# Contractions of an audio tower padded to 128 rows with zeros, and the first experts' gate moved to one ScalarE function

## The chip, the cores and the metric

The kernel runs on one core of one Trainium2 chip. The metric is the device time of one execution in microseconds. On the core, TensorE (PE, with PEld for its weight loads), VectorE (DVE), ScalarE (ACT), GpSimd (POOL) and SyncE (SP) each run a program of their own, and semaphores tie the programs together.

## The reference

Sixteen audio signals of 40,000 samples become 250 tokens each of C = 192 features. Then come two blocks, each an attention and a mixture of experts, all with a residual and a layer norm before them:

```python
h = tok(x)              # frames, power spectrum, mel, log, DCT, projection
h = h + attn(ln(h))     # 12 heads of 16; softmax over the 100 largest scores of each row
h = h + ffn0(ln(h))     # 8 experts of width 192, the best 2 of them per token
h = h + performer(ln(h))# 12 heads; relu features (64) of q and k, linear attention
h = h + ffn1(ln(h))     # 8 experts of width 128 and 8 of 256, the best 8 of them per token
```

The first experts compute, per expert, with `gu = min(x Wgu + bgu, 7)`:

```python
glu = gate * sigmoid(gate * 1.702)
activated = (max(up, -7) + 1.0) * glu
down = activated @ Wd + bd          # then weighted by the router's softmax over 2
```

The second experts compute `gelu(x w1) w2`, weighted by the router. All experts are computed for all tokens and the weights of those not chosen are zero.

## The kernel before, in words

All tensors are float32. One batch is 250 tokens, kept as two halves of 125 on the partitions (`h`, `xn`, token-major) or as 250 columns with the features on the partitions (`xT`, feature-major, made by TensorE transposes and ScalarE copies). A contraction over the 192 features is two matmuls (`two_k`, L421 to L426), one over 128 rows and one over the remaining 64; where a bias is added through the matmul, the second has 65 rows and row 64 of `xT` or `oT` is one:

```python
KT = [(0, 128), (1, C - 128)]
```

The front end takes the first 72 us. **Attention** (72 to some 1600 us) works in 48 units of four heads, three units a batch. A unit's q and k are projected (L425), copied to `qk` by ScalarE (L823 and next), and multiplied to scores by TensorE, per head and half a matmul over the head's 16 rows at partition 32 s (`a_scores`, L503). VectorE then finds the 100th largest of each row with counts, MAX8 and MATCH_REPLACE8 (L1099 to L1260), with ScalarE passes (L863) for counts and exponentials; TensorE transposes (L523) and multiplies by v with a row of ones (L537). The units run as a software pipeline written out by hand per engine in `periods` (L129): six units, two batches, per turn of the loop. VectorE's L1031 is a one-element memset that carries a wait; L1063 adds the projection to the residual.

**First experts** (1600 to 2300 us, m = 0) and **second experts** (2736 to the end, m = 1) run by batch in `batches` (L100): two batches per loop turn, 12 slots a batch. A slot's up matmuls go to one of three PSUM banks (`m_up`), its down matmuls two slots later (`m_down`, L644). In the first experts a slot is gate and up of 128 hidden columns (L425 on `w_b_g` and `w_b_u`, two K tiles each, so four matmuls), in the second two times 128 columns of `w1`. For the next batch, slot 1 issues the transpose of x, slot 2 the router, slot 6 `comb_transpose` (L610): the router's weights, transposed, are copied by ScalarE (L926), sent by DMA to one row, and GpSimd (`spread`, L396 and next) broadcasts the row to 128 partitions (L397) and in the first experts copies the pieces of it that go with split slots to `cmid` (L404). One slot of the first experts on VectorE before the change is `m0_slot`: L1360 gate with bias and limit, L1367 the product of tanh + 1 and the weighted gate of the slot before, L1371 up, L1377 hidden of the slot before, L1385 gate times the router's weight. The tanh is ScalarE's (L955). In slot 0 the last of these waits for `cmid_set`.

**Performer attention** (2300 to 2736 us) also runs by batch: L710 makes the features of q and L721 those of k from block-diagonal `w_c_bd`, L731 the context (34 columns), L743 the output; q, k and v come from L425.

## Time and profile before

| | us |
|---|---|
| median of 3 runs | 3517.85 (3483.70 to 3550.44) |
| profiled execution | 3520.7 |
| span of its instructions | 3518.6 |
| PE busy | 3252.2 (92%) |
| DVE busy | 2011.4 (57%) |
| ACT busy | 1497.0 (43%) |
| POOL busy | 149.2 (4%) |

The page's slices divide the span into 40 parts of 88 us. The clock line stands at 5 tenths for the whole of attention, between 7 and 9 afterwards. PE busy time includes matmuls that wait for their weights, so a full PE slice doesn't tell that columns are streamed all the time. The share of each engine is an average over the stages, which differ, so the rows below go stage by stage.

### The profile page before, as it was taken

How to read it: one execution, taken by the hardware profiler on the slowest of the kernel's cores; microseconds unless marked ns; L12 is line 12 of the kernel's file. 1: busy time of each engine (PE TensorE's matmuls, PEld its weight loads, DVE VectorE, ACT ScalarE, POOL GpSimd, SP SyncE). 2: the span in 40 equal slices, each digit the busy share in tenths (PEclk: the TensorE clock that was granted, in tenths of full speed). 3: DMA queues.
4: the chain of work that ended last, by engine and by line, in shares of the span. 5: the costliest groups of instructions: out<-in, count | busy, mean ns of one | idle time of the engine just before them, and what ended most of it. 6: DMA issues, size and time to landing. Idle time of an engine off the chain costs nothing.

```text
span 3518.6 us, 42014 instructions
## 1 busy us (share of the span) xinstructions
PE 3252.2 (92%) x11650; PEld 2192.2 (62%) x11650; DVE 2011.4 (57%) x7288; ACT 1497.0 (43%) x4811; POOL 149.2 (4%) x125
## 2 busy tenths in 40 slices
PE   6798998999998998569999999999999899999999
PEld 3366666666665666545555555567777566666666
DVE  3498888988888889933756656722332222222222
ACT  1788888888888888610111111111111122222221
POOL 0000000000000000000101101100000000011100
PEclk7555555555555555555979988977777799999999
DMA  2000000000000000010000000000000000000000
GB/s 95 1 1 1 1 1 1 1 1 1 1 1 1 1 1 1 1 63 1 1 0 1 1 1 1 1 0 0 0 0 0 1 5 5 3 5 5 5 5 7
DMA packets 6175, 19.30 MB, mean 5 GB/s; under 512 B 1798, under 2 KB 4844, under 8 KB 5228
## 3 DMA queue, kind: packets, MB, share of 16 engines
q1 hardware_dynamic: 3120, 13.85, 1.1%
q10 hardware_dynamic: 2848, 3.46, 0.3%
q14 instruction: 171, 1.40, 0.1%
q8 instruction: 36, 0.59, 0.1%
HBM read 13.85 MB, written 3.07 MB: 5 GB/s over the span
## 4 chain that ended last, share of the span: by engine, by line
PE 67%; DVE 15%; ACT 9%; issue 7%; DMA 1%; DVEq 0%; POOL 0%; ACTq 0%; SPq 0%; POOLq 0%
PE bank L425 34%; PE bank L644 13%; ACT late L863 5%; PE bank L503 4%; PE bank L537 3%; PE bank L743 2%; PE bank L710 2%; PE bank L523 2%; PE bank L432 2%; ACT pair L863 1%; PE bank L731 1%; PE bank L721 1%; DVE late L1245 1%; DVE late L1238 1%; DVE late L1099 1%
## 5 line engine op out<-in xcount | busy, mean ns | idle before, releaser
L863 ACT ACTIVATE late<-arena,late 125x250 bf16<-125x250 f32 x1152 | 562.1, 498 | 1.2 <-DVE late L1156 1.2
L1396 DVE TENSOR_TENSOR pair<-pair,arena 128x500 f32<-128x500 f32 x192 | 144.7, 754 | 589.3 <-PE bank L644 575.6
L425 PE MATMUL bank<-xT,late 128*128 128x250 f32 (+1 forms) x1536 | 480.8, 421 | 0.0
L537 PEld LDWEIGHTS bank<-vaug,late 125*125 125x125 f32 x1536 | 335.9, 325 | 191.6 <-ACT late L873 139.0
L537 PE MATMUL bank<-vaug,late 125*125 125x17 f32 x1536 | 353.7, 372 | 82.7 <-ACT late L873 82.5
L503 PE MATMUL bank<-late 16*125 16x251 f32 x768 | 375.0, 656 | 14.9 <-ACT late L823 10.3
L425 PEld LDWEIGHTS bank<-xT,late 128*128 128x128 f32 (+1 forms) x1536 | 240.4, 190 | 192.0 <-issue 191.2
L955 ACT ACTIVATE arena<-arena 128x250 f32<-128x250 f32 x192 | 79.1, 412 | 627.4 <-DVE arena L1360 627.4
L960 ACT ACTIVATE pair<-bank 128x500 f32<-128x500 f32 x192 | 112.7, 587 | 539.6 <-PE bank L425 539.4
L644 PE MATMUL bank<-late,pair 128*125 128x192 f32 x1536 | 305.4, 343 | 0.0
L523 PE MATMUL bank<-w_ident,late 125*125 125x125 f32 x768 | 225.1, 447 | 70.4 <-DVE late L1260 69.8
L644 PEld LDWEIGHTS bank<-late,pair 128*125 128x125 f32 x1536 | 248.1, 190 | 62.1 <-issue 60.2
L425 PE MATMUL bank<-xT,w_b_u 128*128 128x250 f32 (+1 forms) x768 | 284.4, 472 | 0.0
L503 PEld LDWEIGHTS bank<-late 16*125 16x125 f32 x768 | 212.3, 314 | 88.2 <-issue 32.2
L425 PE MATMUL bank<-xT,w_b_g 128*128 128x250 f32 (+1 forms) x768 | 266.6, 449 | 0.0
L1360 DVE TENSOR_SCALAR arena<-bank,w_b_bg 128x250 f32<-128x250 f32 x192 | 91.6, 477 | 295.2 <-PE bank L425 278.0
L523 PEld LDWEIGHTS bank<-w_ident,late 125*125 125x125 f32 x768 | 181.1, 327 | 81.0 <-DVE late L1260 74.6
L863 ACT ACTIVATION_READ_ACCUMULATOR late<-arena,late 125x1 f32 x1152 | 226.2, 196 | 0.0
L425 PE MATMUL bank<-xT,w_a_qk 64*128 64x250 f32 (+1 forms) x384 | 220.4, 702 | 0.7 <-ACT xT L807 0.7
L425 PEld LDWEIGHTS bank<-xT,w_b_u 128*128 128x128 f32 (+1 forms) x768 | 127.0, 207 | 144.3 <-issue 144.3
L644 PE MATMUL bank<-w_b_d,pair 128*125 128x192 f32 x768 | 199.7, 388 | 11.5 <-DVE pair L1377 11.1
L863 ACT ACTIVATE pair<-arena,late 125x250 bf16<-125x250 f32 x384 | 187.6, 492 | 9.2 <-DVE late L1156 9.2
(166 smaller groups left out, 4538.5 us busy)
## 6 DMA issues: line engine op xcount, KB each, us to landing
late<-in_d SPq DMA_DIRECT2D x1, 3072.0 KB, 10.4
out_h<-osb ACTq DMA_DIRECT2D x16, 187.5 KB
late<-in_d SPq DMA_DIRECT2D x1, 2304.0 KB, 15.5
arena<-in_frames SPq DMA_DIRECT2D x1, 1562.5 KB
w_b_g<-in_b_g SPq DMA_DIRECT2D x1, 1536.0 KB
w_b_u<-in_b_u SPq DMA_DIRECT2D x1, 1536.0 KB
w_b_d<-in_b_d SPq DMA_DIRECT2D x1, 1152.0 KB
w_a_qk<-in_a_qk SPq DMA_DIRECT2D x1, 768.0 KB
```

What stands on the lines that cost most here:

```text
L425: ins = pe.matmul(dst, lhs(t, rows), rhs(t, rows), start=t == 0, stop=t == 1)
L432: ins = pe.transpose(dst[0:rows, t * N + half * P:t * N + half * P + P], src[:, half, 128 * t:128 * t + rows], ident[0:P, 0:P])
L503: ins = pe.matmul(bank[2 + s % 2][0:P, half * (N + 1):(half + 1) * (N + 1)], qk[r:r + DH, qk_slot(u), 0, half * P:half * P + P], qk[r:r + ...
L523: ins = pe.transpose(bank[4][0:P, kh * N + half * P:kh * N + half * P + P], p_sb[:, s % 2, half, kh * P:kh * P + P], ident[0:P, 0:P])
L537: ins = pe.matmul(bank[5][0:P, at:at + VW], pT[:, s % 2, kh, half * P:half * P + P], vaug[:, p, kh, UH * g + s, :], start=kh == 0, stop=kh ...
L644: ins = pe.matmul(D[0:P, half * C:(half + 1) * C], hid[:, s % 2, i, half * P:half * P + P], wd, start=(m == 1 and s == 0 and i == 0 and ha ...
L710: ins = pe.matmul(feat_bank(p, u)[:, i * N:(i + 1) * N], bd[0:rows, t, :], qT[0:rows, p, 0, tile, :], start=True, stop=True)
L863: ins = sc.activation(mk[:, n_par(u), t, :] if k == 3 else junk[:, t, :], s_sb[:, ub, t, 0:N], ACT.Sign, bias=thr[:, (n_par(u) + k + 1) % ...
L955: sc.activation(tanh[:, s % 2, :], gate[:, s % 2, :], ACT.Tanh, scale=ALPHA / 2).then_inc(tanh_set, 1)
L960: sc.activation(gl[:, s % 2, :, :].rearrange("p i n -> p (i n)"), bank[1 + s % 3][:, 0:2 * N], ACT.Gelu_apprx_tanh).then_inc(gelu_set, 1)
L1360: dv.tensor_scalar(gate[:, s % 2, :], U[:, 0:N], w["b_bg"][:, s:s + 1], LIMIT, ALU.add, ALU.min).then_inc(gate_set, 1)
L1396: dv.tensor_tensor(hid[:, s % 2, :, :], gl[:, s % 2, :, :], c, ALU.mult).then_inc(hid_set[1], 1)
```

## The change

Every contraction now has 128 rows. `xn` and `o_sb` are 256 wide, with column 192 one and the others above 192 zero, set once at the start, so both transposes give 128 rows and the row of ones comes with them; ScalarE copies both tiles at once (128x500). The packed weights had 256 rows with zeros already; `w_c_qk` is padded per half, `b_bd` and `combT` have zero rows. For the scores, GpSimd fills `qz`, zero except for the head's 32 rows, by four copies a unit (`a_pad`), and the scores wait for `qz_set`. In the first experts ScalarE evaluates gate times sigmoid straight from PSUM, and VectorE's slot has three operations. The factors 2.0 and 0.5 that the tanh form needed are gone. `divide()` multiplies the two halves apart. The core of the diff:

```diff
-KT = [(0, 128), (1, C - 128)]
+CP = 256
+GATE_MAX = LIMIT / (1.0 + float(np.exp(-ALPHA * LIMIT)))
...
+        w["c_qk"] = sb("w_c_qk", [128, 2, 2, CP])
...
-        xn = sb("xn", [P, 2, 2, C])
+        xn = sb("xn", [P, 2, 2, CP])
...
+        qz = own([128, 2, UH, N], late)
...
-        o_sb = sb("o_sb", [P, 2, HEADS, DH])
+        o_sb = sb("o_sb", [P, 2, CP])
...
-        combT = sb("combT", [16, 2, N])
+        combT = sb("combT", [128, 2, N])
...
+            pool.wait_ge(under_set, 1)
+            pool.wait_ge(stat_set[0], B)
+            pool.memset(qz, 0.0).then_inc(pads_set, 1)
+
+            def a_pad(u):
+
+                n = u[3]
+                pool.wait_ge(qk_set, n + 1)
+                ge(pool, s_ps, UH * (n - 1))
...
+                pool.tensor_tensor(carrier[0:1, 1:2], carrier[0:1, 2:3], carrier[0:1, 2:3], ALU.add)
+                for s in range(UH):
+                    r = 32 * s
+                    ins = pool.tensor_copy(qz[r:r + 32, qk_slot(u), s, :], qk[r:r + 32, qk_slot(u), 0, 0:N])
+                ins.then_inc(qz_set, 1)
...
-            def two_k(dst, lhs, rhs, bias=False):
-
-                for t, rows in KT:
-                    rows += bias and t == 1
-                    ins = pe.matmul(dst, lhs(t, rows), rhs(t, rows), start=t == 0, stop=t == 1)
+            def two_k(dst, lhs, rhs):
+
+                for t in (0, 1):
+                    ins = pe.matmul(dst, lhs(t), rhs(t), start=t == 0, stop=t == 1)
                 return ins
...
             def a_scores(u, s):
                 n = u[3]
                 if s == 0:
-                    pe.wait_ge(qk_set, n + 1)
+                    pe.wait_ge(qz_set, n + 1)
...
-                                    qk[r:r + DH, qk_slot(u), 0, half * P:half * P + P],
-                                    qk[r:r + DH, qk_slot(u), 1, :], start=True, stop=True)
+                                    qz[:, qk_slot(u), s, half * P:half * P + P],
+                                    qk[:, qk_slot(u), 1, :], start=True, stop=True)
...
-                sc.copy(xT[:, p, 0, :], bank[0][:, 0:N])
-                sc.copy(xT[0:C - 128, p, 1, :], bank[0][0:C - 128, N:2 * N]).then_inc(xt_set[ph], 1)
+                sc.copy(xT[:, p, :, :].rearrange("q t n -> q (t n)"), bank[0][:, 0:2 * N]).then_inc(xt_set[ph], 1)
...
-                            sc.wait_ge(gate_set, 12 * b + s + 1)
-                            ge(sc, act_set, 12 * b + s - 1)
-                            sc.activation(tanh[:, s % 2, :], gate[:, s % 2, :], ACT.Tanh,
-                                          scale=ALPHA / 2).then_inc(tanh_set, 1)
+                            sc.wait_ge(up_ps[0], 12 * b + s + 1)
+                            ge(sc, gc_set, 12 * b + s - 1)
+                            sc.activation(glu[:, s % 2, :], bank[1 + s % 3][:, 0:N], ACT.Gelu_apprx_sigmoid,
+                                          bias=w["b_bg"][:, s:s + 1]).then_inc(glu_set, 1)
...
-                    U = bank[1 + s % 3]
-                    dv.wait_ge(up_ps[0], n + 1)
                     if s == 0:
-                        dv.wait_ge(bup1_set, 1)
-                    ge(dv, gc_set, n - 1)
-                    dv.tensor_scalar(gate[:, s % 2, :], U[:, 0:N], w["b_bg"][:, s:s + 1], LIMIT,
-                                     ALU.add, ALU.min).then_inc(gate_set, 1)
+                        dv.wait_ge(cmid_set, b + 1)
+                    dv.wait_ge(glu_set, n + 1)
+                    ge(dv, hid_set[0], n - 1)
+                    c = cbcs[0][:, p, s, :] if s < E0 else cmid[:, p, s - E0, :]
+                    dv.scalar_tensor_tensor(gc[:, s % 2, :], glu[:, s % 2, :], GATE_MAX, c,
+                                            ALU.min, ALU.mult).then_inc(gc_set, 1)
                 if was:
...
-                    dv.scalar_tensor_tensor(act[:, sw % 2, :], tanh[:, sw % 2, :], 1.0, gc[:, sw % 2, :],
-                                            ALU.add, ALU.mult).then_inc(act_set, 1)
-                if new:
-                    ge(dv, hid_set[0], n - 1)
-                    dv.tensor_scalar(up[:, s % 2, :], U[:, N:2 * N], bup1[:, s:s + 1], LIMIT + 1.0,
-                                     ALU.add, ALU.min).then_inc(u_set, 1)
...
                     dv.scalar_tensor_tensor(hid[:, sw % 2, 0, :], up[:, sw % 2, :], 1.0 - LIMIT,
-                                            act[:, sw % 2, :], ALU.max, ALU.mult).then_inc(hid_set[0], 1)
+                                            gc[:, sw % 2, :], ALU.max, ALU.mult).then_inc(hid_set[0], 1)
                 if new:
...
-                        dv.wait_ge(cmid_set, b + 1)
-                    c = cbcs[0][:, p, s, :] if s < E0 else cmid[:, p, s - E0, :]
-                    dv.tensor_tensor(gc[:, s % 2, :], gate[:, s % 2, :], c, ALU.mult).then_inc(gc_set, 1)
+                        dv.wait_ge(bup1_set, 1)
+                    dv.wait_ge(up_ps[0], n + 1)
+                    dv.tensor_scalar(up[:, s % 2, :], bank[1 + s % 3][:, N:2 * N], bup1[:, s:s + 1],
+                                     LIMIT + 1.0, ALU.add, ALU.min).then_inc(u_set, 1)
```

ScalarE in the first experts, from slot 7 of one batch to slot 6 of the next (L955 tanh, L806 and L807 the copies of xT, L939 the router's exp, L926 the copy of the transposed weights), before:

```order
L955 ACTIVATE arena<-arena 128x250 x7
L806 COPY xT<-bank 128x250
L807 COPY xT<-bank 64x250
L955 ACTIVATE arena<-arena 128x250 x2
L939 ACTIVATE el<-dl 125x2x8
L955 ACTIVATE arena<-arena 128x250 x3
L926 COPY combT<-bank 8x250
```

The same place now (L985 the gate's function, L837 the copy of xT, L969 exp):

```order
L985 ACTIVATE arena<-bank,w_b_bg 128x250 x7
L837 COPY xT<-bank 128x500
L985 ACTIVATE arena<-bank,w_b_bg 128x250 x2
L969 ACT_TABLE_LOAD
L969 ACTIVATE el<-dl 125x2x8
L985 ACT_TABLE_LOAD
L985 ACTIVATE arena<-bank,w_b_bg 128x250 x3
L956 COPY combT<-bank 8x250
```

Two table loads stand round each exp that were not there, and one copy takes the place of two.

VectorE in the first experts, the normalisation of the next batch (L1052) and the slot behind it, before:

```order
L1052 TENSOR_SCALAR xn<-h,mv,rstd 125x192 x2
L1360 TENSOR_SCALAR arena<-bank,w_b_bg 128x250
L1367 SCALAR_TENSOR_TENSOR arena<-arena 128x250
L1371 TENSOR_SCALAR arena<-bank,bup 128x250
L1377 SCALAR_TENSOR_TENSOR pair<-arena 128x250
L1385 TENSOR_TENSOR arena<-arena 128x250
```

Now (L1389 the gate times the router's weight, L1397 hidden of the slot before, L1403 up):

```order
L1083 TENSOR_SCALAR xn<-h,mv,rstd 125x192 x2
L1389 SCALAR_TENSOR_TENSOR arena<-arena 128x250
L1397 SCALAR_TENSOR_TENSOR pair<-arena 128x250
L1403 TENSOR_SCALAR arena<-bank,bup 128x250
```

The weighted gate, which in slot 0 waits for `cmid`, stood last and stands first.

GpSimd, which had nothing in attention between the memsets of the start and the first broadcast, before:

```order
L388 MEMSET t 125x16
L396 ISA
L396 TENSOR_TENSOR carrier<-carrier 1x1
L397 ISA
L397 ISA arena<-arena 128x2000
```

Now (L405 the zeros of qz, L414 and L417 `a_pad`, once per unit):

```order
L401 MEMSET t 125x16
L405 MEMSET late 128x2000
L414 ISA
L414 TENSOR_TENSOR carrier<-carrier 1x1
L417 COPY late<-late 32x250 x4
L414 TENSOR_TENSOR carrier<-carrier 1x1
L417 COPY late<-late 32x250 x4
```

The four copies of a unit go ahead of its scores, 48 times.

## Rows read from the trace of the kernel before

**Rows 1.** The page: the span, and the granted clock in 40 slices (tenths).

```profile
span 3518.6 us, 42014 instructions
...
PEclk7555555555555555555979988977777799999999
```

**Rows 2.** Busy time by stretch: start:end us, PE, PEld, DVE, ACT, POOL (count), PEclk, DMA.

```profile
72.00:1600.00 1528.00, 1322.40 (x4076) 936.35 (x4076) 1239.70 (x5140) 1163.33 (x4102) 7.03 (x7) 0.50 0.01 4
1600.00:2300.00 700.00, 684.21 (x2464) 406.82 (x2462) 429.08 (x1270) 93.95 (x243) 69.12 (x73) 0.88 0.00 1
2300.00:2736.00 436.00, 426.35 (x1731) 314.16 (x1730) 128.13 (x323) 54.67 (x162) 0.00 (x0) 0.73 0.00 0
2736.00:3518.60 782.60, 770.72 (x3284) 512.91 (x3284) 184.82 (x445) 171.26 (x285) 70.72 (x32) 0.97 0.02 4
400.00:1400.00 1000.00, 913.56 (x2846) 654.24 (x2844) 877.21 (x3631) 833.09 (x2953) 0.00 (x0) 0.50 0.00 1
```

**Rows 3.** Timeline, PE, one slot of second experts: start us, us, operation, count.

```profile
3300.56 1.56 PE L644 MATMUL bank<-late,pair 128*125 128x192 f32 x8
3301.96 2.44 PE L425 MATMUL bank<-xT,late 128*128 128x250 f32 x8
3304.33 0.43 PE L644 MATMUL bank<-late,pair 128*125 128x192 f32 x1
```

**Rows 4.** Timeline of the same slot, PEld: [idle before <-releaser].

```profile
3300.56 1.27 PEld L644 LDWEIGHTS bank<-late,pair 128*125 128x125 f32 x8 [0.32 <-issue]
3301.80 0.35 PEld L425 LDWEIGHTS bank<-xT,late 128*128 128x128 f32 x2
3302.48 0.29 PEld L425 LDWEIGHTS bank<-xT,late 64*128 64x128 f32 x2 [0.32 <-issue]
```

**Rows 5.** Timeline, PE, comb_transpose of a batch in first and second experts.

```profile
1837.88 0.38 PE L610 MATMUL bank<-w_ident,comb 125*8 125x125 f32 x2
...
2974.09 0.38 PE L610 MATMUL bank<-w_ident,comb 125*16 125x125 f32 x2
```

**Rows 6.** Timeline, POOL, what follows the same two comb_transposes.

```profile
1856.78 0.18 POOL L402 TENSOR_TENSOR carrier<-carrier 1x1 f32<-1x1 f32 x1 [7.55 <-issue]
1856.92 2.06 POOL L404 COPY arena<-arena 64x1000 f32<-64x1000 f32 x2
...
2990.35 4.20 POOL L397 PARTITION_BROADCAST arena<-arena  x1 [5.98 <-issue]
```

**Rows 7.** Busy time by stretch: 3.3 us of attention, 10 us of first experts twice.

```profile
529.70:533.00 3.30, 2.72 (x18) 2.12 (x17) 1.86 (x7) 2.14 (x8) 0.00 (x0) 1.00 0.01 5
1770.00:1780.00 10.00, 10.00 (x29) 6.92 (x27) 2.80 (x9) 0.51 (x2) 0.00 (x0) 0.50 0.00 0
1800.00:1810.00 10.00, 10.00 (x39) 5.79 (x38) 7.49 (x19) 1.24 (x3) 2.44 (x2) 1.00 0.00 0
```

**Rows 8.** Timeline, PE, Performer attention: from one L710 run to the next.

```profile
2518.49 5.15 PE L710 MATMUL bank<-arena,w_c_bd 128*128 128x250 f32 x12
...
2539.36 5.09 PE L743 MATMUL bank<-cbd,arena 128*125 128x34 f32 x24
2544.26 4.06 PE L710 MATMUL bank<-arena,w_c_bd 128*128 128x250 f32 x11
```

**Rows 9.** Lines of DVE, 400:1400: busy us, mean ns | idle before, releasers.

```profile
L1031 DVE MEMSET carrier<- 1x1 f32 x140 | 8.3, 59 | 37.0 <-ACT late L863 21.8 <-issue 12.4
...
L1063 DVE TENSOR_TENSOR hb<-h,bank 125x384 f32<-125x384 f32 x12 | 6.7, 554 | 29.9 <-PE bank L425 29.7
```

**Rows 10.** Line of ACT, 1600:3518; and of L1367: durations min/median/max in ns.

```profile
L939 ACT ACT_TABLE_LOAD x16 | 20.5, 1283 | 0.3
...
L1367 DVE SCALAR_TENSOR_TENSOR arena<-arena x178: 402/410/2214, 1639.8 to 2289.8; 128x250 f32<-128x250 f32 x178
```

**Rows 11.** Timeline, PE, attention: the scores of one unit's head pair, and what follows.

```profile
899.46 2.02 PE L503 MATMUL bank<-late 16*125 16x251 f32 x4
901.41 0.81 PE L537 MATMUL bank<-vaug,late 125*125 125x17 f32 x3
```

More of the change, by code:

```diff
@@ L263, in build @@
         cmid = own([128, 2, E0 // 2, N])
[L264 to L265 removed]
+        glu = own([128, 2, N])
         up = own([128, 2, N])
         gc = own([128, 2, N])
[L268 removed]
         phase()
@@ L374, in _ @@
                 for name in LOADS[k]:
-                    sp.dma_start(w[name][:], d[name]).then_inc(loaded[k], 16)
+                    if name == "b_bd":
+                        sp.wait_ge(consts_set, 1)
+                        sp.dma_start(b_bd[0:E0, :], d[name]).then_inc(loaded[k], 16)
+                    elif name == "c_qk":
+                        for i in (0, 1):
+                            sp.dma_start(w["c_qk"][:, :, i, 0:C],
+                                         d[name][:, :, i * C:(i + 1) * C]).then_inc(loaded[k], 16)
+                    else:
+                        sp.dma_start(w[name][:], d[name]).then_inc(loaded[k], 16)
         @block.gpsimd
@@ L387, in _, with a_period @@
             pool.memset(carrier[0:1, 1:4], 0.0)
+            pool.memset(b_bd[:], 0.0)
+            pool.memset(w["c_qk"][:], 0.0)
+            pool.memset(combT[:], 0.0)
             pool.memset(t8[:], -BIG).then_inc(consts_set, 1)
+            pool.wait_ge(under_set, 1)
[5 more added lines that the diff above has]
+                ge(pool, s_ps, UH * (n - 1))
+                if isinstance(n, int) and n == 0:
+                    pool.wait_ge(pads_set, 1)
+                pool.tensor_tensor(carrier[0:1, 1:2], carrier[0:1, 2:3], carrier[0:1, 2:3], ALU.add)
[3 more added lines that the diff above has]
+                ins.then_inc(qz_set, 1)
+            a_pad(unit(0, 0, 0, 0))
+            def a_period(b, g, p):
+                if unit(b, g, p, -1):
+                    a_pad(unit(b, g, p, -1))
+            periods(pool, a_period)
             def spread(m, b, p):
@@ L688, in c_qk @@
                 for i in (0, 1):
[L689 to L693 removed]
+                    for tile in (0, 1):
+                        ins = two_k(bank[1 + i][:, tile * N:(tile + 1) * N],
+                                    lambda t: w["c_qk"][:, t, i, 128 * tile:128 * tile + 128],
+                                    lambda t: xT[:, p, t, :])
                 ins.then_inc(cq_ps, 1)
             def c_v(b, p):
[L697 removed]
+                token_major(bank[0], b, p, w["c_v"], C).then_inc(cv_ps, 1)
             def feat_bank(p, u):
@@ L708, in c_qp @@
                         pair = 2 * u + i
-                        rows, tile, t = (128, 0, pair) if pair < 4 else (C - 128, 1, pair - 4)
-                        ins = pe.matmul(feat_bank(p, u)[:, i * N:(i + 1) * N], bd[0:rows, t, :],
-                                        qT[0:rows, p, 0, tile, :], start=True, stop=True)
+                        tile, t = pair // 4, pair % 4
+                        ins = pe.matmul(feat_bank(p, u)[:, i * N:(i + 1) * N], bd[:, t, :],
+                                        qT[:, p, 0, tile, :], start=True, stop=True)
                     ins.then_inc(f_ps, 1)
@@ L718, in c_kp @@
                         u = 3 + 2 * half + tile
-                        rows = KT[tile][1]
                         ge(pe, f_set, 7 * b + u - 1)
                         pe.matmul(feat_bank(p, u)[0:P, 0:n * 128],
-                                  qT[0:rows, p, 1, tile, half * P:half * P + P],
-                                  bd[0:rows, 0:n, :], start=True, stop=True).then_inc(f_ps, 1)
+                                  qT[:, p, 1, tile, half * P:half * P + P],
+                                  bd[:, 0:n, :], start=True, stop=True).then_inc(f_ps, 1)
             def c_ctx(b, p):
@@ L983, in c_qk @@
                 for i in (0, 1):
-                    for tile, (_, rows) in enumerate(KT):
-                        sc.activation(qT[0:rows, p, i, tile, :],
-                                      bank[1 + i][0:rows, tile * N:(tile + 1) * N], ACT.Identity,
-                                      bias=bhalf[0:rows, 2 * i + tile:2 * i + tile + 1],
+                    for tile in (0, 1):
+                        sc.activation(qT[:, p, i, tile, :],
+                                      bank[1 + i][:, tile * N:(tile + 1) * N], ACT.Identity,
+                                      bias=bhalf[:, 2 * i + tile:2 * i + tile + 1],
                                       scale=float(DH) ** -0.25).then_inc(cq_set, 1)
@@ L1021, in _ @@
         def _(dv):
-            for p in (0, 1):
-                dv.memset(xT[C - 128:C - 127, p, 1, :], 1.0)
-            dv.memset(oT[C - 128:C - 127, 1, :], 1.0).then_inc(under_set, 1)
+            for pad in (xn[:].rearrange("p a g c -> p (a g) c"), o_sb[:]):
+                dv.memset(pad[:, :, C + 1:CP], 0.0)
+                ins = dv.memset(pad[:, :, C:C + 1], 1.0)
+            ins.then_inc(under_set, 1)
             dv.wait_ge(consts_set, 1)
```

77 lines of the change are left out of this document (30 added, 47 removed).

## The prediction

> **What bounds the kernel now.** I read the page first for the span and the clock by slices [rows 1], then busy time by stage [rows 2], because one core works through stages with different limits, then the timeline inside one batch of each stage. The profiled execution took 3520.7 us (span 3518.6 and 2.1 around it). That is 2.9 above the median of the runs, 3517.85, and the sum below is made against 3520.7. From 1600 us on, TensorE is busy 97 to 98% of every stage, so what it spends on each matmul is what counts there; in attention the clock stands at 0.50 of full speed and VectorE's 1240 of 1528 us is next to TensorE's 1322 [rows 2].
>
> The TensorE rows of one second-expert slot show the first cost. A slot is 8 up matmuls and 8 down matmuls and lasts 3304.33 - 3300.56 = 3.77 us [rows 3]. The eight of 128x192 run at (1.56 - 0.43)/7 = 0.161 us from start to start, so 250 columns should take 0.161 x 250/192 = 0.21. But the up matmuls, whose rows alternate between 128 and 64, take 2.37/8 = 0.296. The weight-load rows say why: at each change of row count the load is held 0.32 us for no releaser ("issue"), while eight down loads of 128 rows follow one another in 1.27 without a gap [rows 4]. I read this as: a load of 64 rows isn't brought in while a 128-row matmul runs, nor the other way round.
>
> The second cost is the clock. In the first experts there are stretches in which TensorE is 10.00 us of 10 busy on these alternating matmuls and is still granted 0.50; at 1.00 the same work gets 39 matmuls done in 10 us instead of 29 [rows 7]. So the low level (1.2 GHz) holds through full business where half of the matmuls use half of the rows, and all-128-row work should be granted 2.4 GHz sooner.
>
> The third is a closed loop through GpSimd in the expert stages. In the first experts, comb_transpose for the next batch starts at 1837.88 [rows 5]; the row goes by DMA to GpSimd, which broadcasts it and copies cmid until 1856.92 + 2.06 = 1858.98 [rows 6]: 21.1 us. In the second experts it is 2974.09 [rows 5] to 2990.35 + 4.20 = 2994.55 [rows 6]: 20.5 us. The change leaves this chain as it is.
>
> **The change, part by part.**
>
> *Second experts, 2736 to 3518.6.* Per slot the stalls go: 3.77 - 8 x 0.161 - 8 x 0.21 = 0.80 us; 192 slots give 154. The clock here is already 0.97 [rows 2], 6% at the low level, 47 us at half speed; perhaps half of that is saved at the start of the stage, 12. Against it the loop becomes the limit: chain 20.5, then the first hidden and normalise about 1.5 and the copy of xT 0.4 (estimates by VectorE's 0.41 and 0.55, [rows 9, 10]), then the 15.7 us in which TensorE does 5 slots of 2.97 and the router before it can issue the next comb_transpose: 38.1 a batch, where TensorE alone needs 12 x 2.97 + 1.7 = 37.3. That costs 16 x 0.8 = 13. Gain 154 + 12 - 13, about **155**. Bounds: 100 (the up matmuls keep a third of their stalls) and 175 (no loop limit).
>
> *First experts, 1600 to 2300.* 700/16 = 43.75 us a batch [rows 2]. TensorE at 2.4 GHz would need 12 slots of 8 x 0.21 + 4 x 0.161 = 2.32, and 2 for the rest: 30 a batch. So here the loop decides: 21.1 to cmid, then three VectorE operations and normalise, 2.0 (0.41 the product at L1367, [rows 10]), xT 0.4, then 13 us of TensorE (5.5 slots) until the next comb_transpose: 36.5. I add 1.3 for one of the two extra table loads a batch (1.283 each [rows 10]) that the order of ScalarE's instructions shows ahead of and behind the exp, falling on this path, and 2.2 because TensorE, waiting some 6 us for cmid, comes back at the low clock: 40. Gain 16 x 3.75 = 60, and 15 for the first batches, which now run cold: **75**. The five VectorE operations becoming three cost and save nothing by themselves: VectorE is busy 429 of 700 us [rows 2], hidden under TensorE; but the wait on cmid_set moves from the end of slot 0 to its start, ahead of the last hidden of the batch before, so that TensorE's last down stands behind it as well. That is why I let TensorE idle in full. Bounds: 30 (the clock stays as it is, only stalls go) and 130 (43.75 less 35.6, neither addition and a slot less).
>
> *Performer attention, 2300 to 2736.* One batch is 2544.26 - 2518.49 = 25.8 us [rows 8]. The granted clock of 0.73 [rows 2] means 54% of it at the low level, about 13.9 us; all at 2.4 GHz would be 25.8 - 6.95 = 18.8, and the qk, bd and projection stalls (about 14 row changes of 0.08) bring 17.7. The 34-column matmuls of context and output (24 of the output in 5.09 us, [rows 8]) stream little and are not touched, so I keep some of the low level there: 19.5, and 6.3 x 16 with the cold edges of the stage gives **105**. Bounds: 45 (the clock falls as now; stalls go and the padded qk's second tile costs) and 140.
>
> *Attention, 72 to 1600.* In the steady part VectorE is busy 877 of 1000 us, TensorE 914, at 0.50 throughout [rows 2]; there is one rise in it to 1.00, at 529.70 [rows 7], behind a projection of 128 rows. Padded scores, 16 rows made 128, should lift the clock at times. VectorE's idle that ends on TensorE or ScalarE is 21.8 before L1031 and 29.7 before L1063 [rows 9]: 51.5 in 1000, so 71 in the 1373 us that 48 units of 28.6 take (L1031 runs four times a unit: 35 units in 1000 us). No clock takes out more, because the rest is VectorE's own. I take three quarters, 53. New work: GpSimd copies 4 tiles of 32x250 a unit. The nearest row is its COPY of 64x1000 at 1.03 us [rows 6]; with 0.18 fixed (the 1x1 operation's) and the rest by elements that is 0.4 each, 1.6 a unit. GpSimd is idle there (7 us of 1528, [rows 2]), but a VectorE operation on two tensors takes up to 2.2 us instead of 0.41 when GpSimd works [rows 10], so VectorE may lose between nothing and 48 x 1.6 = 77; I take half, 38. The scores now wait on the copies too, but run a unit ahead. Net **15**, bounds -50 and +70.
>
> ScalarE's single 128x500 copies, the dropped factors 2.0 and 0.5, divide() in two halves (0.18 more, 32 times) and the memsets at the start lie beside other work, or are under 6 us; GpSimd's qz memset waits for the first normalisation, and may delay the first score by some 2 us.
>
> Sum: 3520.7 - 155 - 75 - 105 - 15 = **3170 us**.
>
> **The rivals.**
>
> 1. *The clock rises in attention for good.* For it: the rise at 529.70 behind full-row work. Against: a unit's scores come in runs of 2 us [rows 11] with 17-column work and waits between them, and VectorE paces them. VectorE's waits would lose all 71 and GpSimd's copies would fall into what is left of them: 56 more, and 20 more in Performer attention: 3095. Chance 0.15.
>
> 2. *The row count is not what holds the loads.* The 0.32 us could belong to the change of accumulation group or of bank, which padding doesn't alter. Against: down matmuls go to several accumulation groups too and show no 0.32 inside a run of eight [rows 3, 4]. Then the second experts gain nothing, the first 50 and Performer 60 by the clock, attention none: 3520.7 - 110 = 3410. Chance 0.1. The Trainium skill (TensorE: Matmul & The Clock Gate, "LDWEIGHTS (loading the stationary operand)") has a load's time go by its columns and not by the contraction's rows, which speaks for this rival; the loads here do have the same own length, but stand 0.32 apart at a change of rows.
>
> 3. *GpSimd's copies slow VectorE beyond what is gained* (the other side). Place: attention, 48 units, VectorE 88% busy. The price turns on a copy of 32x250 taking longer than 0.4 us, with VectorE held for all of it. All other gains are 335 + 53 = 388, so it cancels at 388/192 = 2.0 us a copy, and is 2% slower from 458/192 = 2.4 us; with 2.4 us, 3590. Against: 1.03 us for eight times the elements [rows 6]. Chance 0.03.
>
> 4. *Separate row groups are lost.* Four heads' scores sit on four groups of 16 rows, and could overlap; padded they can't. For it, nothing: four score matmuls take 0.49 us each from start to start (901.41 less 899.46, [rows 11]), more than the 0.42 of 250 columns at 1.2 GHz. If they had overlapped twofold, 8 x 0.25 us x 48 units = 96 are lost: 3265. Chance 0.04. [...]
>
> **How the numbers follow.** The forecast has 0.68: 3170, by its own bounds 3100 to 3290. Rival 1 has 0.15, 2 has 0.1, 3 has 0.03, 4 has 0.04. For 8 in 10 the range goes from 3075 (most of rival 1) to 3310, leaving out rivals 2 and 3 and the outer parts of rival 1. 2% is 70 us, about what a measurement of this kernel can tell, given runs from 3483.7 to 3550.4. Faster by 2%: the forecast, rivals 1, 4 and most of 2: 0.93. Within: 0.04. Slower: 0.03.
>
> **What would show it.** Right: the weight loads of a second-expert slot without the 0.32 gaps, a slot of 2.97; stretches of first experts at 1.00, with TensorE now idle about 6 us a batch before a down or up; PEclk of Performer attention near 0.9; GpSimd's copies at 0.4 us with VectorE's two-tensor operations in attention a little longer. Wrong: the gaps still there (rival 2); attention's stage longer than 1528 us (rival 3); attention at 1.00 (rival 1); score passes further apart (rival 4). If the first experts stay above 42 us a batch, I've mistaken the loop, its entry in TensorE's order or the cost of the table loads.

## The result and the profile after

The changed kernel takes 3067.29 us (median of 10 runs, 3062.68 to 3071.07) against 3528.29 before (10 runs, 3483.70 to 3566.80); the ratio is 0.8753, with a 95% interval of 0.8730 to 0.8777. It sets against the changed kernel only the five fast runs of before, those within 1.5% of its fastest; the two medians as they stand would give 0.869. So it is 12.5% faster; forecast was 3170 from 3520.7, 10.0%. By the ratio, 3520.7 would become 3082, inside the stated range of 3075 to 3310; the 3067.29 itself lies 8 us below that range. The profiled execution took 3063.66, its span 3061.8.

I cut both spans, of one profiled execution each, at the same four events: the first score, the last matmul with v, the first feature matmul of Performer attention (L710, now L742) and the first comb_transpose of the second experts.

| stage | before | after | gain | forecast |
|---|---|---|---|---|
| attention | 1427.3 | 1378.0 | 49.3 | 15 |
| first experts | 799.3 | 675.1 | 124.2 | 75 |
| Performer attention | 429.5 | 300.4 | 129.1 | 105 |
| second experts | 780.7 | 626.3 | 154.4 | 155 |
| sum | | | 457.0 | 350 |

Busy time by these stretches in the changed kernel (columns as in [rows 2]; the last two lines are a steady piece of attention and 11.5 us of the first experts):

```profile
82.00:1460.00 1378.00, 948.75 (x3911) 808.06 (x3912) 1225.19 (x5052) 1146.99 (x4044) 96.13 (x235) 0.65 0.00 1
1460.00:2135.20 675.20, 549.93 (x2635) 487.31 (x2635) 306.64 (x958) 155.66 (x284) 75.99 (x80) 0.91 0.02 9
2135.20:2435.50 300.30, 285.18 (x1712) 244.93 (x1712) 129.09 (x350) 51.96 (x127) 0.00 (x0) 0.97 0.00 0
2435.50:3061.80 626.30, 604.95 (x3284) 564.07 (x3284) 178.31 (x433) 170.31 (x269) 70.33 (x32) 0.99 0.02 6
400.00:1340.00 940.00, 661.48 (x2764) 565.18 (x2764) 864.40 (x3545) 805.93 (x2849) 68.50 (x165) 0.66 0.00 1
1772.00:1783.50 11.50, 6.48 (x21) 5.31 (x21) 2.76 (x8) 1.04 (x2) 2.16 (x3) 0.71 0.00 0
```

The clock is the first thing to see: 0.65 for attention, where it was 0.50, and 0.91, 0.97 and 0.99 behind it, where it was 0.73 in Performer attention [rows 2]. The second is that TensorE no longer fills the first experts: 550 of 675 us.

**Second experts.** The timeline of TensorE over one slot, and below it the weight loads of that slot:

```profile
2700.61 1.85 PE L462 MATMUL bank<-xT,late 128*128 128x250 f32 x8
2702.31 1.46 PE L679 MATMUL bank<-late,pair 128*125 128x192 f32 x8
2703.60 0.80 PE L462 MATMUL bank<-xT,late 128*128 128x250 f32 x3
```

```profile
2700.45 1.62 PEld L462 LDWEIGHTS bank<-xT,late 128*128 128x128 f32 x8
2702.10 1.37 PEld L679 LDWEIGHTS bank<-late,pair 128*125 128x125 f32 x8
```

Eight up loads follow one another in 1.62 us, and none of the 0.32 us gaps of [rows 4] is left. A slot lasts 2703.60 - 2700.61 = 2.99 us; the forecast was 2.97, before it was 3.77.

**Performer attention.** One batch on TensorE, first and last lines:

```profile
2225.05 2.97 PE L742 MATMUL bank<-arena,w_c_bd 128*128 128x250 f32 x12
...
2240.58 2.71 PE L774 MATMUL bank<-cbd,arena 128*125 128x34 f32 x24
2243.12 1.09 PE L742 MATMUL bank<-arena,w_c_bd 128*128 128x250 f32 x4
```

A batch lasts 18.07 us. The 24 output matmuls take 2.71 us instead of the 5.09 of [rows 8]: the stage's clock is 0.97, where it was 0.73 [rows 2]. No run takes this stage's padding apart, so that the full rows are what lifts its clock rests on the comparison of the two kernels.

**First experts.** TensorE, GpSimd and VectorE round the end of a batch:

```profile
1755.85 0.38 PE L645 MATMUL bank<-w_ident,comb 125*8 125x125 f32 x2
...
1771.83 1.01 PE L462 MATMUL bank<-xT,w_b_u 128*128 128x250 f32 x4
1777.86 1.64 PE L679 MATMUL bank<-w_b_d,pair 128*125 128x192 f32 x4 [5.02 <-DVE pair L1397]
...
1780.13 1.88 PE L462 MATMUL bank<-xT,w_b_g 128*128 128x250 f32 x4
1781.80 1.87 PE L462 MATMUL bank<-xT,w_b_u 128*128 128x250 f32 x4
...
1788.13 1.01 PE L462 MATMUL bank<-xT,w_b_g 128*128 128x250 f32 x4
...
1796.05 0.38 PE L645 MATMUL bank<-w_ident,comb 125*8 125x125 f32 x2
```

```profile
1765.06 2.25 POOL L435 PARTITION_BROADCAST arena<-arena  x1 [5.80 <-issue]
1774.63 0.18 POOL L440 TENSOR_TENSOR carrier<-carrier 1x1 f32<-1x1 f32 x1 [7.32 <-issue]
1774.77 2.06 POOL L442 COPY arena<-arena 64x1000 f32<-64x1000 f32 x2
```

```profile
1777.06 0.42 DVE L1389 SCALAR_TENSOR_TENSOR arena<-arena 128x250 f32<-128x250 f32 x1 [7.78 <-POOL arena L442]
1777.39 0.41 DVE L1397 SCALAR_TENSOR_TENSOR pair<-arena 128x250 f32<-128x250 f32 x1
```

The loop can be read off. comb_transpose at 1755.85; cmid done at 1774.77 + 2.06 = 1776.83, 21.0 us later; VectorE's weighted gate waited 7.78 us for it, and the last hidden (L1397) stands behind that; so TensorE stands 5.02 us before the last down. It then works at the low clock: four gate matmuls take 1.88 us, and 1.01 later on. The next comb_transpose comes at 1796.05. Over the 15 intervals between the 16 of them the mean is 39.66 us a batch, and 47.28 before.

**Attention.** Lines of VectorE in a steady piece, as in [rows 9] (there 1000 us, here 944), then the durations of the masked maximum's two-tensor operation and of GpSimd's copies (min/median/max in ns):

```profile
L1062 DVE MEMSET carrier<- 1x1 f32 x136 | 8.0, 59 | 24.6 <-issue 12.6 <-ACT late L893 9.3
...
L1094 DVE TENSOR_TENSOR hb<-h,bank 125x384 f32<-125x384 f32 x11 | 6.0, 550 | 1.2 <-PE bank L462 1.2
```

```profile
L1268 DVE SCALAR_TENSOR_TENSOR late<-pair,arena x384: 396/415/671, 155.9 to 1453.0; 125x250 f32<-125x250 bf16 x192
```

```profile
L417 POOL COPY late<-late x188: 382/393/652, 90.6 to 1316.8; 32x250 f32<-32x250 f32 x188
```

The waits for ScalarE and TensorE before these two lines fell from 21.8 + 29.7 to 9.3 + 1.2. A copy's median is 0.393 us, as estimated (0.4). The two-tensor operation's median is 415 ns (413 before), and its longest 671 (422 before); 47 of the 384 are over 425 ns, and none was before.

### The profile page after: what moved, and what is told of

Read it like the earlier page. It is cut to its first block, busy times and chain, and to the rows that moved or that the text cites. A ratio compares the mean times of both kernels' runs of the same rounds, so it can differ in the third digit from the quotient of the medians.

```text
span 3061.8 us, 41737 instructions
## 1 busy us (share of the span) xinstructions
PE 2439.9 (80%) x11650; PEld 2129.3 (70%) x11650; DVE 1872.5 (61%) x6920; ACT 1540.2 (50%) x4746; POOL 249.7 (8%) x369
## 4 chain that ended last, share of the span: by engine, by line
PE 37%; DVE 33%; issue 17%; ACT 6%; POOL 4%; DMA 2%; DVEq 1%; ACTq 0%; POOLq 0%; SPq 0%
PE bank L462 17%; PE bank L679 9%; DVE late L1275 4%; DVE late L1268 4%; DVE late L1278 3%; DVE late L1272 3%; DVE late L1129 3%; DVE late L1200 3%; DVE late L1290 3%; ACT late L893 3%; POOL arena L435 2%; PE bank L742 1%; DVE late L1282 1%; PE bank L774 1%; PE bank L762 1%
## 5 line engine op out<-in xcount | busy, mean ns | idle before, releaser
L462 PE MATMUL bank<-xT,late 128*128 128x250 f32 x1536 | 360.4, 377 | 0.0
L539 PE MATMUL bank<-late 128*125 128x251 f32 x768 | 324.1, 570 | 23.7 <-POOL late L417 21.5
L462 PEld LDWEIGHTS bank<-xT,late 128*128 128x128 f32 x1536 | 286.5, 192 | 26.0
L1389 DVE SCALAR_TENSOR_TENSOR arena<-arena 128x250 f32<-128x250 f32 x192 | 90.3, 471 | 341.9 <-ACT arena L985 197.7
L985 ACT ACTIVATE arena<-bank,w_b_bg 128x250 f32<-128x250 f32 x192 | 90.2, 470 | 361.0 <-PE bank L462 360.8
L539 PEld LDWEIGHTS bank<-late 128*125 128x125 f32 x768 | 206.4, 294 | 57.4 <-POOL late L417 24.4
L679 PEld LDWEIGHTS bank<-w_b_d,pair 128*125 128x125 f32 x768 | 137.0, 196 | 116.2 <-DVE pair L1397 110.1
L462 PE MATMUL bank<-xT,w_b_g 128*128 128x250 f32 x768 | 208.2, 396 | 0.0
L462 PE MATMUL bank<-xT,w_b_u 128*128 128x250 f32 x768 | 202.3, 387 | 0.0
L911 ACT ACTIVATE late<-arena,late 125x250 f32<-125x250 f32 x384 | 173.2, 505 | 9.1 <-issue 9.1
```

The costliest lines, as they stand in the source:

```text
L462: ins = pe.matmul(dst, lhs(t), rhs(t), start=t == 0, stop=t == 1)
L539: ins = pe.matmul(bank[2 + s % 2][0:P, half * (N + 1):(half + 1) * (N + 1)], qz[:, qk_slot(u), s, half * P:half * P + P], qk[:, qk_slot(u) ...
L679: ins = pe.matmul(D[0:P, half * C:(half + 1) * C], hid[:, s % 2, i, half * P:half * P + P], wd, start=(m == 1 and s == 0 and i == 0 and ha ...
L911: ins = sc.activation(e_sb[:, s, half, :], s_sb[:, ub, t, 0:N], ACT.Exp, bias=nmx[:, ub, t:t + 1], scale=float(DH) ** -0.5)
```

## The experiments

The theory behind the forecast has four parts: loads of different row counts stand apart; full rows lift the clock; the first experts are then held by the loop through GpSimd; GpSimd's copies cost VectorE half of their time. The first runs put one part of the change back at a time.

**m1_rows64.** Only the row count of the second experts' second tile:

```diff
+                rows = [128, 128 if m == 0 else C - 128]
...
-                                lambda t: wt[:, t, :], lambda t: xT[:, p, t, :])
+                                lambda t: wt[0:rows[t], t, :], lambda t: xT[0:rows[t], p, t, :])
```

> The changed kernel with one thing put back: the second K tile of the second experts' up matmuls has 64 rows instead of 128. Banks, accumulation groups, order and waits are the same. If the change of row count is what keeps the loads apart, the weight loads stand 0.3 us apart again, a slot takes 3.77 instead of 2.97 us, and the execution takes about 3064 + 192 x 0.8 = 3215. If it is the accumulation group or the bank, it stays at 3064.

Measured: 3212.6 us (4 runs), ratio to before 0.9113 [0.8989, 0.9237]; second experts 776.4 us instead of 626.3, all other stages within 1 us. Its weight loads, in one slot:

```profile
2862.11 0.35 PEld L462 LDWEIGHTS bank<-xT,late 128*128 128x128 f32 x2
2862.79 0.29 PEld L462 LDWEIGHTS bank<-xT,late 64*128 64x128 f32 x2 [0.32 <-issue]
2863.41 0.30 PEld L462 LDWEIGHTS bank<-xT,late 128*128 128x128 f32 x2 [0.32 <-issue]
```

The 0.32 us are back at each change of row count, with the same banks, groups and waits. Rival 2 of the prediction is out: the change of row count it is.

Not every change of row count costs this, however. Where a bias is added through the matmul, the kernel before alternates 128 and 65 rows, and there its loads have no such gap. Two lines of Performer attention before, the output with 65 rows and q and k with 64:

```profile
L425 PEld LDWEIGHTS bank<-w_c_p,oT 65*125 65x125 f32 x64 | 11.8, 196 | 0.0
L425 PEld LDWEIGHTS bank<-xT,w_c_qk 64*128 64x128 f32 x60 | 8.8, 184 | 9.7 <-issue 9.7
```

Over the loads with 64 rows the engine idles 9.7 us for no releaser (every second one follows a change, by 0.32 us), and over those with 65 none. So it is 64 beside 128 rows that stands apart, and 65 beside 128 doesn't. Whether 65 rows would have done in place of 128, for the loads or for the clock, no run tells.

**scores16 and a_proj64.** The scores alone, and attention's projections alone, back on few rows:

```diff
-                                    qz[:, qk_slot(u), s, half * P:half * P + P],
-                                    qk[:, qk_slot(u), 1, :], start=True, stop=True)
+                                    qk[r:r + DH, qk_slot(u), 0, half * P:half * P + P],
+                                    qk[r:r + DH, qk_slot(u), 1, :], start=True, stop=True)
...
-                    ins = two_k(bank[1][:, i * N:(i + 1) * N],
+                    ins = two_short(bank[1][:, i * N:(i + 1) * N],
```

(The first pair of lines is scores16, which also drops GpSimd's copies; the last is a_proj64, where `two_short` has 64 rows, 65 for the output, in the second tile.)

> The changed kernel with the scores alone put back on the head's 16 rows of q and k, without GpSimd's copies and without the zeroed tile; all other contractions stay on 128 rows. If the padded scores are what lets the clock rise in attention and brings VectorE's waits down, attention (first score to last matmul with v, 1378 us in the changed kernel, 1427 before) goes back to 1415 to 1430 and the execution takes about 3105 (3064 + 50 less some 10 that the copies cost VectorE). If the padded projections had done it and the scores' padding only costs copies, attention stays at 1370 to 1378 and the execution takes 3055 to 3064.

> The changed kernel with attention's projections (q and k, v, output) put back on 64 and 65 rows in their second K tile; the scores stay padded. With the scores alone put back, attention took 1386 us against 1378 with both padded and 1427 with neither. If the padded projections are what shortened attention, it goes back to 1410 or more, and the execution takes 3096 or more. If either padding does it, because VectorE then bounds the stage, attention stays at 1378 to 1390 and the execution at 3064 to 3076.

Measured: 3074.28 us and 3076.24 us, attention 1386.2 and 1385.8 against 1378.0 with both and 1427.3 with neither. The steady piece of attention, scores16 first, then a_proj64:

```profile
400.00:1340.00 940.00, 771.04 (x2751) 607.97 (x2752) 848.96 (x3530) 800.98 (x2831) 0.00 (x0) 0.57 0.00 1
```

```profile
400.00:1340.00 940.00, 734.43 (x2770) 573.96 (x2770) 864.27 (x3547) 806.07 (x2845) 71.54 (x170) 0.62 0.00 1
```

The clock is 0.57 and 0.62, and 0.66 with both, and TensorE's busy time falls from 771 and 734 to 661; VectorE's stays at 849 to 864 of 940. So each padding lifts the clock by itself, and either brings 41 of the 49 us. VectorE, busy some 90% of this piece in all three, bounds most of what is left. (The changed kernel and the seven runs of this section that leave its attention as it is give 1377 to 1381 us for it, so 8 us are more than their scatter.) For scores16 I had offered full loss or none: it lost 8, nearer to none. Those 8 are a net. All of attention before, and below it in scores16:

```profile
81.70:1509.00 1427.30, 1251.09 (x3911) 895.34 (x3912) 1212.23 (x5037) 1152.03 (x4074) 0.00 (x0) 0.50 0.00 1
84.90:1471.50 1386.60, 1099.34 (x3912) 866.31 (x3912) 1212.92 (x5052) 1146.60 (x4044) 0.00 (x0) 0.57 0.00 1
```

VectorE is busy 1212 us in both, where GpSimd copies nothing, and 1225 with the copies. So the copies cost VectorE some 12 us, and its idle time is 215 us before, 174 in scores16 and 153 with everything padded.

**copies_twice.**

```diff
+                for s in range(UH):
+                    r = 32 * s
+                    pool.tensor_copy(qj[r:r + 32, qk_slot(u), :], qk[r:r + 32, qk_slot(u), 0, 0:N])
                 for s in range(UH):
```

> The changed kernel with GpSimd's four copies of a unit made twice, the first time into a tile that nobody reads; 192 copies of 0.43 us more. If VectorE loses only what its lines show in the changed kernel (the masked maximum's two-tensor operation at 0.55 us beside a copy, 0.41 without, 69 times, some 10 us in all), the execution takes 3064 + 10 = 3074 at most. If VectorE is held for the whole of each copy, as the outer bound of the prediction had it, it takes 3064 + 82 = 3146.

Measured: 3076.70 us, 9.4 more; attention 1386.8, 8.8 more. The second set, 82 us of GpSimd's time, costs a tenth of it: VectorE is busy 1232.9 us in attention instead of 1225.2, and the rest may be that the scores wait longer for the later set of copies. The Trainium skill (SBUF — State Buffer, "Who interferes with whom") calls the port pair that VectorE and GpSimd share an exclusive lock. The longest two-tensor operation, 671 against 415 ns, agrees with a wait of part of a 393 ns copy. Only 47 of the 384 are lengthened, in the changed kernel and here alike, so the sum on this line is small: 168.6 us instead of 157.9.

**old_gate and gate_last.** The old gate with all the padding, and the new gate with VectorE's operations in another order (the diff is gate_last's; old_gate puts the tanh form back as it was):

```diff
                 if was:
...
                     dv.scalar_tensor_tensor(hid[:, sw % 2, 0, :], up[:, sw % 2, :], 1.0 - LIMIT,
                                             gc[:, sw % 2, :], ALU.max, ALU.mult).then_inc(hid_set[0], 1)
                 if new:
...
+                    dv.wait_ge(glu_set, n + 1)
                     dv.tensor_scalar(up[:, s % 2, :], bank[1 + s % 3][:, N:2 * N], bup1[:, s:s + 1],
                                      LIMIT + 1.0, ALU.add, ALU.min).then_inc(u_set, 1)
+                    if s == 0:
+                        dv.wait_ge(cmid_set, b + 1)
...
+                    dv.scalar_tensor_tensor(gc[:, s % 2, :], glu[:, s % 2, :], GATE_MAX, c,
+                                            ALU.min, ALU.mult).then_inc(gc_set, 1)
```

> The changed kernel with the first experts' gate put back: tanh on ScalarE and five VectorE operations a slot, the wait on cmid at the end of slot 0; all padding stays. If the first experts (39.7 us a batch in the changed kernel) are held by the loop through GpSimd, the gate hardly matters: 38 to 41 us a batch and 3045 to 3085 in all, a little less where the two table loads a batch stood on the loop. If the gate's two operations less were what made the first experts faster, a batch goes back to 44 or more and the execution to 3130 or more.

> The changed kernel, new gate and wait on cmid kept, but VectorE's three operations of a slot in the order hidden of the slot before, up, weighted gate; so in slot 0 the wait on cmid stands behind the last hidden of the batch before, as it did with the old gate. Putting back the old gate gave 3041 us and 38.0 us a batch. If the place of the wait was what the new gate cost, this too comes to 38.0 to 38.5 a batch and 3036 to 3050. If the two table loads a batch were what it cost, it stays at 39.5 and 3060 to 3068.

Measured: 3040.91 and 3039.28 us; a batch of the first experts takes 37.97 and 37.96 us, against 39.66 with the change as made. So the new gate made the kernel 26 us slower than the padding alone, and all of that by the order of its operations. In slot 0 the last hidden of the batch before stood behind the wait for cmid. gate_last changes the order in every slot, and so doesn't show the wait's place by itself: behind cmid, the changed kernel's timeline has one more wait on hidden, of 0.64 us, that gate_last's has not, and so up to 0.64 of the 1.7 us a batch may belong to the other slots. The five operations and the two table loads a batch cost nothing that can be seen: with the wait back at the end, the two gates are 1.6 us apart. For old_gate I had expected 3045 to 3085: it came out below, since I had not priced the order.

**late_cmid and late_cmid_old_gate.** Only slots 8 to 11 read cmid, so slot 0 can wait for the broadcast alone:

```diff
                     if s == 0:
+                        dv.wait_ge(bc_set[0], b + 1)
+                    if s == E0:
                         dv.wait_ge(cmid_set, b + 1)
```

(GpSimd's next broadcast waits for cmid_set too.)

> The changed kernel with the first experts' slot 0 waiting for GpSimd's broadcast instead of its copy to cmid, which only slots 8 to 11 read; those wait for the copy, at slot 8. In the changed kernel's trace the broadcast of one batch ends at 1767.3 and cmid at 1776.8, 9.5 us later, and TensorE stands 5.02 us before the last down and runs at half clock for 5.6 us after it. If the loop through GpSimd is the bound of the first experts, a batch falls from 39.7 us to what TensorE alone needs, 30 to 31.5, and the execution takes 3064 - 16 x 8.7 = about 2925 (2900 to 2945). If the bound is something else, such as the router's chain or ScalarE's table loads, a batch stays above 37 us and the execution above 3020.

> The same change of wait, with the first experts' old gate (tanh and five VectorE operations a slot, no table load). If the gate's price lies only in where slot 0 waits, the two gates are alike once that wait is short: within 15 us of the run with the late cmid and the new gate, 2915 to 2940. If VectorE's five operations of some 0.45 us against TensorE's 2.34 us a slot become the bound, a batch takes 32 us or more and this is slower by 16 us and more than with the new gate. If the table loads are what the new gate costs (2 x 1.28 a batch), this is 20 to 40 us faster.

Measured: 2952.41 us, ratio 0.8375 [0.8318, 0.8433], and 2953.58, 7 and 14 us above the ranges expected; 32.28 and 32.22 us a batch. A steady piece of late_cmid's first experts:

```profile
1700.00:1931.00 231.00, 221.03 (x1162) 199.67 (x1160) 140.12 (x427) 69.33 (x125) 32.90 (x35) 1.00 0.00 0
```

TensorE is busy 221 of 231 us at 1.00. The loop was the bound, and the gates are alike without it. The batch is 32.2 and not 30 to 31.5: 12 slots of 2.34 are 28.1, the transposes, router and the bias matmul 2.1, and two waits on hidden 1.9 (0.63 and 0.76 in the timeline, and behind them the next matmuls start 0.89 and 1.02 later than in a slot without a wait); I had left the last out.

**copy_carriers.** GpSimd's one-element additions as copies:

```diff
-                pool.tensor_tensor(carrier[0:1, 1:2], carrier[0:1, 2:3], carrier[0:1, 2:3], ALU.add)
+                pool.tensor_copy(carrier[0:1, 1:2], carrier[0:1, 2:3])
...
-                batches(pool, body)
+                for b in range(B):
+                    body(b, b % 2, b == 0, b == B - 1)
```

> The changed kernel with GpSimd's one-element additions ahead of the broadcast and of cmid (they only carry a wait) written as one-element copies, and GpSimd's expert loops written out. In the trace the 5.8 us before the broadcast and the 7.3 us before the cmid addition have no releaser, and in GpSimd's program an extra instruction stands ahead of each that goes with changing between additions and broadcasts; with copies it stands there once. If these are what those waits are, the chain from comb_transpose to cmid falls from 21 to some 8 us, the first experts go to 32.2 us a batch as with the late cmid, the second from 37.9 to 37.3, and the execution takes 2935 to 2950. If the waits belong to the broadcast or the copy itself, the execution stays at 3055 to 3064.

Measured: 2946.32 us, ratio 0.8346 [0.8283, 0.8410]; first experts 33.04 us a batch, second 36.68 (37.87 in the changed kernel). The second experts' first interval, from 34.0 to 25.3 us, makes most of that difference; the 14 others have a mean of 37.50, and 38.15 in the changed kernel. GpSimd in one batch of the first experts:

```profile
1751.61 0.18 POOL L434 COPY carrier<-carrier 1x1 f32<-1x1 f32 x1 [27.91 <-DMA arena<-combT]
1751.77 2.41 POOL L435 PARTITION_BROADCAST arena<-arena  x1
1754.24 0.19 POOL L440 COPY carrier<-carrier 1x1 f32<-1x1 f32 x1
1754.37 2.17 POOL L442 COPY arena<-arena 64x1000 f32<-64x1000 f32 x2
```

The 5.80 and 7.32 us ahead of the broadcast and of cmid are gone; the two follow one another. So they belonged to the change between additions and broadcasts. (The run also writes GpSimd's loops out, which was not tried alone; but the two times stood inside a batch, between instructions of one turn of the loop.) The Trainium skill (GPSIMD Engine Reference, "2.1 Instruction dispatch") gives about 6 us for the first call after a loadable kernel was brought in, with no instruction of its own in the profile; 5.80 us in the changed kernel's trace is of that size, and 7.32 is longer. That such a load is what takes the time here, no run shows.

**all_three.** late_cmid, gate_last's order and copy_carriers together.

> Late cmid, VectorE's order with the weighted gate last, and GpSimd's copies as carriers, together on the changed kernel. Late cmid alone gave 2952, with TensorE at full clock and 1.4 us of waits a batch in the first experts. If TensorE is the bound there, the other two have nothing left to give in the first experts, and only the second experts gain, 0.6 us a batch: 2940 (2930 to 2950). If gate_last's 26 us and the carriers' are additional to late cmid's, 2915 or less.

Measured: 2916.85 us (2915.70 to 2918.86, 4 runs), ratio to before 0.8267 [0.8204, 0.8329]. It beats both kernels, the changed one by 150 us. It lies between the two cases that I had offered, 2 us above the 2915 of the second. A batch of the first experts takes 31.15 us, so VectorE's order takes away some of the waits on hidden (one of 0.30 is left of 0.63 and 0.76). The second experts gain 0.65 us a batch from the second comb_transpose on (38.15 to 37.50), the 0.6 that I had put on the loop, and 8.7 us more in their first interval, which I had not counted.

**before_late_cmid.** The late wait alone, on the kernel before.

> The kernel before with the late wait on cmid alone: 64-row tiles, old gate. Before, a batch of the first experts took 47.3 us, with stretches at half clock in which TensorE never waited. If those stretches come from the mixed rows and not from waits on the loop, they stay and the late wait gives little: a batch 44 to 47.3 and 3460 to 3520 in all (same chip, kernel before about 3520). If the loop's waits were what brought the clock down, a batch goes to 40 us (12 slots of 3.12 and the rest) and the execution to 3400.

Measured: 3489.03 us (10 runs, 3451.80 to 3525.07), ratio 0.9838 [0.9772, 0.9903]; in the profiled execution a batch of the first experts takes 43.0 us, 11 of the 15 intervals 39.8 to 40.7, the first 49.8, and three 50.6 to 51.1. From those three:

```profile
1930.00:1940.00 10.00, 10.00 (x22) 5.67 (x21) 4.66 (x19) 1.04 (x3) 0.00 (x0) 0.50 0.00 0
1940.00:1950.00 10.00, 10.00 (x21) 5.50 (x21) 3.25 (x13) 0.52 (x2) 0.00 (x0) 0.50 0.00 0
1970.00:1980.00 10.00, 10.00 (x47) 6.76 (x47) 6.93 (x17) 1.86 (x5) 2.11 (x3) 0.97 0.00 0
1980.00:1990.00 10.00, 10.00 (x22) 5.58 (x22) 3.95 (x18) 1.04 (x3) 0.00 (x0) 0.50 0.00 0
```

TensorE is busy 10.00 of 10 in all four lines and granted 0.50 in three; the third, in between, has 0.97 and twice the matmuls. So with 64 and 128 rows mixed, low stretches stay without any wait. The rest, 4 us a batch, I put on the loop; but the kernel before varies by 83 us between executions, and with one profile of each kernel that part is not shown. Of the two accounts the first is nearer in time. The same edit gives 57 us here and 115 on the padded kernel.

## Why the prediction was right or wrong

*Second experts: right.* 155 forecast, 154.4 measured; a slot of 2.97 came out at 2.99, a batch of 38.1 at 38.15 from the second comb_transpose on. m1_rows64 shows that the row count is the cause, and copy_carriers that the loop was the limit: without GpSimd's 5.7 us ahead of the broadcast it is 37.50.

*First experts: the mechanism right, one term mis-sized.* The batch was to take 40 us, bound by the loop with some 6 us of TensorE's idle and a piece at the low clock; it takes 39.66, with 5.02 and the piece. The 60 for the steady batches came out by some luck: from the third comb_transpose on, the 13 intervals go from 576 to 513 us, so 13 batches gain 4.9 each where I had 16 of 3.75. What failed is "15 for the first batches, which now run cold". I had taken the stage to begin at 1600, but its first comb_transpose is at 1524.86, and the first two batches lie mostly in what I had counted as attention:

```profile
1525.00:1658.00 133.00, 116.19 (x256) 66.75 (x255) 38.63 (x126) 10.22 (x27) 9.19 (x10) 0.50 0.05 19
```

That is 133 us of the kernel before, all at 0.50; the changed kernel takes 82.3 for the same two intervals: 51, not 15. The rest, 10, lies outside the comb_transposes.

That the gate's three operations "cost and save nothing by themselves" was right (gate_last against old_gate, 1.6 us apart). That the wait on cmid moves ahead of the last down was seen; what the new order costs, 26 us, was inside the 40 and not told apart. The 1.3 for a table load in the loop is not to be seen: the old gate, without one, has batches as long as gate_last.

*Performer attention: a term mis-sized.* 105 against 129: a batch of 18.07 us instead of 19.5. The step that failed is "I keep some of the low level there": with 128 rows everywhere else, the 34-column matmuls came out in 2.71 us for 24 where they had taken 5.09, and the stage's clock at 0.97. There was no low level left to keep, and the term for it was too large.

*Attention: a term mis-sized.* The waits that go were put at 53 us; by the two lines they are 51.5 less some 11 per 1000 us, 55 in all, and VectorE's whole idle time in the stage falls by 62, from 215 to 153. GpSimd's copies were put at 38; VectorE's busy time rises by 13, from 1212 to 1225, and copies_twice takes 9 for as many copies again. The step that failed was "I take half" of a bound of 77, without asking how often a two-tensor operation and a copy meet.

*The rivals.* Rival 2 fell by m1_rows64, rival 3 by copies_twice. Rival 1 came in part: the clock in attention is 0.65 and not 1.00. Rival 4, separate row groups, was put aside by a misreading. The program's float32 matmul is two in the trace, so the four of [rows 11] are one head's two halves, in one row group, and tell nothing of overlap between groups. Two heads' scores stand together at the start of attention, before and after, both at a granted clock of 0.50:

```profile
81.71 2.04 PE L503 MATMUL bank<-late 16*125 16x251 f32 x8 [0.83 <-ACT late L823]
82.03 3.71 PE L539 MATMUL bank<-late 128*125 128x251 f32 x8 [2.73 <-POOL late L417]
```

Eight matmuls on two row groups take the 2.0 us of four, so they do run side by side, and padded they run one after the other. It cost little because 172 of the 192 heads' scores stand alone, in runs of four, and scores16, which has the groups back, is 8 us longer in attention. The sum erred by 107 us, in the three terms named, all to the same side.

## What to carry to other kernels

Look for neighbouring matmuls of different row counts: at the weight loads' gaps the profile says what a change of rows costs (here 64 beside 128 had gaps and 65 beside 128 had none), and zeros were cheaper here, where the buffers had room. Ask first whether the short matmuls run side by side, as padding ends that. When TensorE gets faster, write down the loop that goes through the slowest helper: here a wait ahead of the last hidden, and a buffer waited for eight slots before it was read, held more than the gate could give. And cut stages at events of the program, not at round times: 36 us of this forecast's error came from one such cut.

## What the runs showed of the hardware

- GpSimd loses 5.8 and 7.3 us between one-element additions and broadcasts; with copies in the additions' place these times are gone, and with the loops written out the execution is 121 us faster (3067.29 to 2946.32).
- The kernel before varied by 83 us over ten runs, the changed one by 8. In before, low stretches of the clock come and go in fully busy time with mixed rows; with full rows there is little of that left.
- In matmuls of 250 columns, weight loads stand 0.32 us apart where 64 and 128 rows meet (m1_rows64); where 65 and 128 rows meet, in matmuls of 192, they don't (the kernel before).
- Score matmuls of two heads on separate row groups overlap: eight take 2.04 us at a clock of 0.50, and padded 3.71.
- Padding does not lengthen one head's matmuls: four on 128 rows take 1.88 us at the low clock, on 16 rows 2.02 [rows 11]:

```profile
899.00 1.88 PE L539 MATMUL bank<-late 128*125 128x251 f32 x4
```
